# Dense chunks of a graph kernel: the bias moved from three products on TensorE into the weights

### What is the reference?

```python
x = _layernorm(x + _L0_gnn_ref(...), axis=-1)                 # norm1
# _L1_gnn_ref, for a node without messages:
gate = jax.nn.sigmoid(x @ gate_w + gate_b)
combined = jnp.concatenate([x, messages], axis=-1)
h_new = jax.nn.relu(layer_norm(combined @ upd_w + upd_b, upd_g, upd_beta))
y = gate * h_new + (1.0 - gate) * x
x = _layernorm(x + y, axis=-1)                                # norm2
```

### Which lines change?

With each row's mean taken off, a normalized row sums to zero, so adding one to each value makes a weight of bias/128 in every row of the matrix add up to the bias. `w_ud` is `w_ut` plus that. The three bias products of a chunk go, and each tile's product starts its own accumulation. In place of the scaling of 8 tiles on ScalarE stands scale and shift (`act_apply`, the same instruction that norm2 uses), with a shift of 1 - mean/deviation that VectorE works out in two small instructions (`dve_shift_to_one`). These stand in VectorE's list behind `dense.dve_z` in stage A, and behind `msg.dve_z` and ahead of `dense.dve_mix` in stage C. The shift of a whole row by a constant is taken off again by norm2.

```diff
--- before.py
+++ after.py
@@ -77,7 +77,7 @@
         eps_col = sb("eps_col", [128, 1])
         w_gat = sb("w_gat", [F, F + HEADS])
         w_ma, w_mb, w_ub = (sb(n, [F, F]) for n in ("w_ma", "w_mb", "w_ub"))
-        w_ut = sb("w_ut", [F, F + 1])
+        w_ut, w_ud = sb("w_ut", [F, F + 1]), sb("w_ud", [F, F + 1])
         v_er = sb("v_er", [F, HEADS])
         bias_m, bias_u = sb("bias_m", [3, 4 * F], bf16), sb("bias_u", [3, 3 * (F + 1)], bf16)
         bias_g = sb("bias_g", [3, 2 * (F + HEADS)], bf16)
@@ -352,6 +352,9 @@
                     elif width > F:
                         V.memset(full[:, F:width], 0.0)
                     link(V.tensor_scalar(full[:, 0:F], bc[row][:, :], small[:, 1:2], None, ALU.subtract))
+                    if row == "ub":
+                        link(V.scalar_tensor_tensor(out=w_ud[:, :], in0=full[:, :], scalar=1.0 / F, in1=w_ut[:, :],
+                                                    op0=ALU.mult, op1=ALU.add))
                     half_row = scratch[:, 1280:1280 + F].bitcast(bf16)[:, 0:width]
                     for n in range(3):
                         link(V.tensor_copy(half_row, full))
@@ -510,6 +513,17 @@
                                                in1=self.r[0:p, step.ring(2), c], op0=ALU.mult, op1=ALU.mult)\
                     .then_inc(self.s_shift, 1)
 
+            def dve_shift_to_one(self, dve, step):
+
+                V, p, c = nc.vector, self.parts, self.cut(step)
+                dve.wait_ge(self.s_rstd, self.count(step))
+                nb = self.nb[0:p, step.ring(2), c]
+                V.scalar_tensor_tensor(out=nb, in0=self.st[0:p, step.ring(2), c, 1], scalar=-1.0,
+                                       in1=self.r[0:p, step.ring(2), c], op0=ALU.mult, op1=ALU.mult)\
+                    .then_inc(self.s_links, 1)
+                dve.wait_ge(self.s_links, self.count(step))
+                V.tensor_scalar(nb, nb, 1.0, None, ALU.add).then_inc(self.s_shift, 1)
+
             def dve_apply(self, dve, step, n, tiles_):
 
                 x_of, _, lag, items = self.sets[n]
@@ -618,12 +632,14 @@
 
                     after(pe, s["scaled"], self.nb * (it.n - len(self.banks)) + b + 1)
                     whole = bank[self.banks[it.ring(len(self.banks))][b]][0:p, 0:len(tiles_) * self.width]
-                    nc.tensor.matmul(whole, ones_bf[0:3, 0:p], self.bias3[0:3, 0:len(tiles_) * self.width],
-                                     start=True, stop=False)
+                    if self.bias3 is not None:
+                        nc.tensor.matmul(whole, ones_bf[0:3, 0:p], self.bias3[0:3, 0:len(tiles_) * self.width],
+                                         start=True, stop=False)
                     for t in tiles_:
                         last = t == tiles_[-1]
                         ins = nc.tensor.matmul(self.h(it, t, self.width), self.xt[par][:, t * p:(t + 1) * p],
-                                               self.wx[:, 0:self.width], start=False, stop=last and not self.m_of)
+                                               self.wx[:, 0:self.width], start=self.bias3 is None,
+                                               stop=(last or self.bias3 is None) and not self.m_of)
                         if self.m_of:
                             ins = nc.tensor.matmul(self.h(it, t), self.mt[par][:, t * p:(t + 1) * p], self.wm[:, :],
                                                    start=False, stop=last)
@@ -740,7 +756,7 @@
         norm1 = Norm("norm1", NP, [(lambda it: tiles(xbuf, it), T, 0, CHUNKS)])
         norm2 = Norm("norm2", NP, [(lambda it: tiles(xbuf, it), T, 0, CHUNKS)], factor=True)
         dense = MixedLayer("dense", NP, T, lambda it: tiles(xbuf, it), lambda it: tiles(z_dense, it), xt_dense,
-                           junk_dense, [[2, 3, 4]], (w_ut, None, bias_u, bc["ug"], bc["ubeta"]),
+                           junk_dense, [[2, 3, 4]], (w_ud, None, None, bc["ug"], bc["ubeta"]),
                            g2_of=lambda it: norm2.factors[:, it.ring(2), :], t_banks=(0, 0))
         s_cadd = sem("c_added")
 
@@ -863,6 +879,8 @@
                             count(it, u)
                     if it.back(2).on(PART_A):
                         dense.dve_z(dve, it.back(2))
+                    if it.on(PART_A):
+                        norm1.dve_shift_to_one(dve, it)
                     if it.back(3).on(PART_A):
                         norm2.dve_apply(dve, it.back(3), 0, range(OUT_SPLIT, T))
                     if it.back(2).on(PART_A):
@@ -937,7 +955,7 @@
                         copy_feat(chunk, 0)
                         copy_rows(chunk, 1)
                     if it.on(PART_A):
-                        norm1.act_scale(act, it, 0, range(T))
+                        norm1.act_apply(act, it, 0, range(T))
                     if it.back(2).on(PART_A):
                         norm2.act_rstd(act, it.back(2))
                     if chunk.on(QUADS):
@@ -1317,6 +1335,8 @@
                         norm2.dve_apply(dve, chunk.back(3), 0, range(OUT_SPLIT, T))
                     if old.on(EG):
                         msg.dve_z(dve, old)
+                    if chunk.on(CHUNKS):
+                        norm1.dve_shift_to_one(dve, chunk)
                     if chunk.back(2).on(CHUNKS):
                         dense.dve_mix(dve, chunk.back(2))
                         norm2.dve_stats(dve, chunk.back(2))
@@ -1374,7 +1394,7 @@
                     if new.on(EG):
                         msg.act_copy_group(act, new, 0)
                     if chunk.on(CHUNKS):
-                        norm1.act_scale(act, chunk, 0, range(T))
+                        norm1.act_apply(act, chunk, 0, range(T))
                     if new.on(EG):
                         msg.act_copy_group(act, new, 1)
                     if old.on(EG):
```

### What did one profiled run look like?

One profiled execution on the slowest core, in us unless ns is written; L12 is line 12 of the kernel. 1 busy time (PEld: TensorE's weight loads), 2 busy tenths in 40 slices (PEclk: granted clock), 3 DMA queues, 4 the chain that ended last, 5 costly groups with the idle time before them and its releaser, 6 DMA issues. The chain is left out here.

```text
span 2737.5 us, 37408 instructions
## 1 busy us (share of the span) xinstructions
PE 1510.3 (55%) x7126; PEld 1212.6 (44%) x7126; DVE 2095.9 (77%) x5882; ACT 1724.2 (63%) x7133; POOL 1578.0 (58%) x1313
## 2 busy tenths in 40 slices
PE   0088888888788810000003666666566666477775
PEld 0066676776677610000002444445444444366664
DVE  4368677677778689977762888887798888688887
ACT  0168677677777600266653777777777777577775
POOL 0177676677667644000006877776767775088887
PEclk9967555556555555555555666665766666677776
DMA  3334343343344300133335565555555554233332
GB/s 116 126 119 134 118 128 122 114 126 124 119 129 125 99 8 0 40 127 128 128 128 134 151 161 144 145 152 143 152 148 142 154 144 119 83 100 106 106 107 66
DMA packets 177869, 322.55 MB, mean 118 GB/s; under 512 B 67066, under 2 KB 74712, under 8 KB 177184
## 3 DMA queue, kind: packets, MB, share of 16 engines
q1 hardware_dynamic: 90484, 231.93, 23.8%
q0 software_dynamic: 87200, 88.94, 15.6%
HBM read 167.73 MB, written 128.18 MB: 108 GB/s over the span
## 5 line engine op out<-in xcount | busy, mean ns | idle before, releaser
L832 POOL DMA_INDIRECT arena<-in_x,idx x400 | 574.4, 1436 | 153.4 <-issue 106.6
L595 PE MATMUL bank<-ident,arena 128*128 128x128 f32 (+1 forms) x1184 | 241.7, 350 | 429.0 <-ACT arena L501 343.6
L625 PE MATMUL bank<-w_ut,arena 128*128 128x129 f32 (+1 forms) x1968 | 450.8, 365 | 0.0
L464 DVE BATCH_NORM_STATS2 norm_st<-arena 128x6 f32<-128x256 f32 (+1 forms) x1084 | 387.4, 418 | 47.3 <-DMA arena<-in_x 38.0
L534 ACT ACTIVATE arena<-arena,norm_nb,norm_r 128x128 f32<-128x128 f32 (+1 forms) x990 | 401.0, 481 | 15.3 <-DVE norm_nb L508 15.3
L611 ACT ACTIVATE arena<-bank 128x512 f32<-128x512 f32 (+1 forms) x296 | 169.7, 590 | 346.6 <-PE bank L595 284.8
L625 PEld LDWEIGHTS bank<-w_ut,arena 128*128 128x128 f32 (+1 forms) x1968 | 346.9, 249 | 78.3 <-issue 65.0
L595 PEld LDWEIGHTS bank<-ident,arena 128*128 128x128 f32 (+1 forms) x1184 | 180.5, 183 | 447.3 <-ACT arena L501 344.9
L1284 POOL DMA_INDIRECT edge_feat<-x_rows,idx x200 | 310.5, 1552 | 61.0 <-issue 60.1
L1511 POOL DMA_INDIRECT out_rows<-arena,idx x200 | 268.6, 1343 | 81.0 <-issue 75.5
L1284 POOL DMA_INDIRECT edge_feat<-g_rows,idx x200 | 251.1, 1256 | 92.9 <-POOL idx L1278 47.5
(11 more groups left out here) (239 smaller groups left out, 4038.3 us busy)
## 6 DMA issues: line engine op xcount, KB each, us to landing
out_rows<-arena SPq DMA_DIRECT2D x98, 512.0 KB
arena<-c_rows SPq DMA_DIRECT2D x50, 512.0 KB, 4.1
arena<-in_x POOLq DMA_DIRECT2D x50, 512.0 KB, 8.1
arena<-in_x SPq DMA_DIRECT2D x48, 512.0 KB
xs_rows<-arena SPq DMA_DIRECT2D x50, 250.0 KB
xd_rows<-arena SPq DMA_DIRECT2D x50, 250.0 KB
arena<-xd_rows SPq DMA_DIRECT2D x50, 250.0 KB
g_rows<-arena SPq DMA_DIRECT2D x50, 250.0 KB
```

Source lines behind the costliest of these rows:

```text
L464: ins = V.bn_stats(pair.rearrange("p k s -> p (k s)"), x_of(step.back(lag))[:, t:t + 2, :].rearrange("p k f -> p f k"))
L595: ins = nc.tensor.transpose(bank[self.t_banks[g]][:, t * p:(t + 1) * p], rows[:, t, :], ident[0:p, 0:p])
L625: ins = nc.tensor.matmul(self.h(it, t, self.width), self.xt[par][:, t * p:(t + 1) * p], self.wx[:, 0:self.width], start=False, stop=last a ...
L832: nc.gpsimd.indirect_dma_start(out=rows2[:, p2, k * F:(k + 1) * F], out_offset=None, in_=x, in_offset=bass.IndirectOffsetOnAxis(ap=idx2[:, ...
```

### How long did it take before?

| | |
|---|---|
| time, median of 3 (lowest to highest) | 2738.91 us (2735.14 to 2742.25) |
| the profiled execution: time, span | 2739.11 us, 2737.5 us |
| busy, share of the span | PE 55%, DVE 77%, ACT 63%, POOL 58% |
| 60 to 1030 us (most of stage A): busy PE, DVE, ACT, POOL | 698, 683, 610, 632 of 970 us; granted TensorE clock 0.61 |
| 1510 to 2590 us (most of stage C): the same | 687, 913, 802, 751 of 1080 us; clock 0.68 |

### Did it help?

Change in run time: +0.88%.

The changed kernel took 2762.93 us (median of 7, 2760.48 to 2764.48), the kernel before 2735.14 us beside it (median of 7, 2732.65 to 2751.79): a ratio of 1.0088, 95% interval 1.0067 to 1.011. It is slower by 0.9%, as forecast, but made up of larger parts than forecast.

What follows compares the result with a forecast made beforehand. The prediction took hand-overs between engines in program order, not a full engine, to bound each step. It summed 2739 - 22 (stage A) + 36 (ScalarE, stage C) + 10 (VectorE, stage C) = 2763 us, range 2718 to 2800.

Steps and rivals of the forecast that it cites:

- a gain in stage A less than the loss in stage C: Whole kernel: -22 us in stage A against +36 and +10 us in stage C; slower by over 0.3%, chance 0.60.
- the bias products lie on stage A's cycle: Stage A: three bias products lie on the hand-over cycle and cost about 1.2 us a step.
- ScalarE pays 0.73 us a step: Stages A and C: scale with shift on 8 tiles takes 0.73 us more; +36 us over stage C's 50 steps.
- VectorE's wait for the deviation: Stage C: mixing starts some 2.4 us later, overrunning VectorE's spare time by 0 to 0.8 us a step, 10 us in all.
- taking the products out of stage C gives nothing: Stage C: TensorE idles beside the dense bias products, so removing them gains nothing.
- The way to the other side: Stage A keeps 1.2 us a step, stage C has ScalarE slack: about 2717 us; faster by over 0.3%, chance 0.22.

### Why was the prediction right?

The main cause: ScalarE's scaling with a shift takes 3.18 us for the 8 tiles of a chunk where scaling alone took 2.43 us, and in both large stages ScalarE's work lies on the cycle of hand-overs that sets the step. With that instruction changed alone the kernel before took 2825.56 us instead of 2744.26 us beside it, a ratio of 1.029: +36 us in stage A (the 48 chunks beside the gather of edges) and +51 us in stage C (the 50 chunks beside the edge messages). Against it stand the bias products: with them taken out alone the kernel took 2663.47 us, a ratio of 0.9709, with -72 us in stage A and only -6 us in stage C. So the trade won 34 us in stage A, where the products lay on the cycle, and lost 53 us in stage C, where they did not. In the whole time the two parts alone cancel, +81 and -81 us. Their sums by stage are -36 and +45 us, so about 8 us of what stage C lost are in neither; no run shows where they arise.

Point by point:

- *Forecast: 2763 us, slower, by a gain in stage A less than the loss in stage C.* Measured 2762.93 us, 27.8 us above the kernel before beside it (18 to 30 us by the interval), where 24 were forecast. The direction has its reason, but that the total is this close is luck, because errors cancel: the gain in stage A was forecast as 22 us and was 34, the loss in stage C as 46 us and was 53, and another 5 us or so of the two profiles lie in the last stage and ahead of stage A, where the change does nothing; no run looked into those.
- *Forecast: the bias products lie on stage A's cycle and cost 1.2 us a step.* The path held, the size did not. Taken out alone they gave 72 us, 1.5 us for each of 48 steps. Before the change, stage A's steps spread from 14.5 to 17.35 us, and the longest ran at the lower level of the clock throughout, with TensorE busy for 15.55 of 17.00 us. Without the products most steps are 14.88 us, with 8 products of the weights that take 3.70 us or 2.16 us alike: there ScalarE's cycle sets the step. So a step at the lower level gained up to 2.5 us, and the shortest ones next to nothing. The granted clock rose as well, over 200 to 800 us from 0.59 to 0.65 with the products out alone and to 0.67 in the changed kernel; what part of the 72 us is the clock's was not measured.
- *Forecast: ScalarE pays 0.73 us a step, +36 us in each stage.* Right in stage A: its steps are 15.60 us in the changed kernel and 14.88 us with the products out alone, 0.72 us apart; the two runs' stage A differ by 782.4 - 744.4 = 38 us. In stage C, steps whose dense transposes (TensorE's, for each group of which ScalarE waits) run at the upper of the clock's two levels, 2.4 GHz, grew by 0.6 us (from 17.05 to 17.63 or a little more), which is 30 us in 50 steps. The Trainium skill, "ScalarE: Activation LUTs", in its section "What ACT_TABLE_LOAD costs", says that each operand of an activation that is a pointer to one value per partition adds about 93 ns; the trace agrees, with 481 ns for scale and shift and 390 ns for scale alone.
- *Forecast: VectorE's wait for the deviation adds some 10 us in stage C.* This is the step that failed. The wait is there, 1.93 us in the step read, but with VectorE's two instructions moved to where they wait 0.13 us in nearly every step, the kernel took 2763.94 us and stage C 946.5 us against 945.7: no gain. Put alone into the kernel before, they do lengthen stage C, by 19 us. That the longer steps of the changed kernel leave VectorE this time is likely, but no run shows it.
- *In its place: TensorE's clock, of which the forecast says nothing.* Stage C lost 53 us, some 23 us more than the 30 us that 0.6 us in 50 steps make. With scale and shift alone it had lost nearly as much (+51 us), and successive steps showed the dense transposes at 0.60 and 0.65 us, and then 1.06 and 1.12 us, while ScalarE waited for them: the same work at the upper and at the lower level. The steps last 17.63 us with the fast pair and 18.90 us with the slow one. TensorE idles longer ahead of them (before the edge messages' products 2.45 us in most steps and 2.97 us in the one shown, in place of 1.70 us), and in some steps the clock is still at its lower level (1.2 GHz) when they come. With eight unread products a step on TensorE the granted clock went from 0.65 to 0.77, stage C from 945.7 to 892.8 us and the kernel to 2707.97 us, 0.9869 of the time before the change. Of the 98 groups of dense transposes in stage C, 83 took under 0.7 us before the change, 48 after it, 39 with scale and shift alone and 96 with the unread products. That shows that the clock can take or give 50 us in this stage; the split of the loss into 30 and 23 us is worked out from step lengths and not measured by itself, as the added products sped up the messages' products as well and were not tried in the kernel before. The Trainium skill, "TensorE: Matmul & The Clock Gate", in "HAM oscillation — how this bites in real kernels", tells of kernels whose TensorE falls back to its slow clock in waits between bursts of products; stage C of this trace agrees, with the levels and the 0.65 and 0.77 just given. In stage A the granted clock rose from 0.59 to 0.67 while TensorE's busy time in 200 to 800 us fell from 499 to 413 us; no run looked into why.
- *Forecast: taking the products out of stage C gives nothing, for TensorE idles beside them.* Right within 6 us, with 887.4 us against 893.0.
- *The way to the other side, 2717 us, just below the stated range: stage A keeps a gain of 58 us and stage C hides ScalarE's cost.* Stage A kept 34 us, and stage C hid none of the cost: it lost 51 us to ScalarE's instruction alone.

### What carries over to other kernels?

Work taken from an engine that idles beside it and put on the engine that the hand-overs turn on is a loss, even if little is put there: in stage C, 91 ns more on each of 400 activations cost 51 us, and 150 products less gave 6. The same trade won 34 us in stage A, where the products lay on the cycle, so ask the question stage by stage. Before trading, list the step lengths one by one: steps of unequal length can have different bounds, and a piece of work need not be worth its own time in any of them (up to 2.5 us in some steps here and next to nothing in others, for products priced at 1.2 us). Scale with a shift per partition has a price on ScalarE over scale alone (481 and 390 ns; the function changed with it, from Copy to Identity, and no run separates the two); a shift of zero costs as much as one that is needed (482 ns).

### What did the runs show of the hardware?

Adding work made the kernel faster: eight products that nothing reads, in a stretch of stage C in which TensorE would idle, took the kernel from 2762.93 to 2707.97 us (from 1.0088 to 0.9869 of the kernel before beside each), through the granted clock (0.65 to 0.77 in the stretch read). And lengthening another engine's work by 0.75 us a step made TensorE's own instructions slower: the same four transposes took 0.60 us or 1.06 us, by the level of the clock that they met, and the groups under 0.7 us in stage C fell from 83 to 39 of 98.
